# A GpSimd product of one element per partition, ahead of each scatter in the last expert layer

**Profile.** One profiled execution on the slowest core, in us unless ns is written; L12 is line 12 of the kernel. 1 busy time (PEld: TensorE's weight loads), 2 busy tenths in 40 slices (PEclk: granted clock), 3 DMA queues, 4 the chain that ended last, 5 costly groups with the idle time before them and its releaser, 6 DMA issues. The chain is left out here.

```text
span 1950.7 us, 59169 instructions
## 1 busy us (share of the span) xinstructions
PE 1710.7 (88%) x21927; PEld 1414.0 (72%) x21927; DVE 1420.5 (73%) x3326; ACT 937.4 (48%) x2353; POOL 894.0 (46%) x1729
## 2 busy tenths in 40 slices
PE   5999999999978983999699999999999999857740
PEld 4888888888857763999478888878888888634420
DVE  6777777777757885665887888878888888644324
ACT  2111111111137660676567777767777777423320
POOL 3333333333301666566233544445555555547771
PEclk9999999999989995999799999999999999889875
DMA  8900000000030001222433433333334334345537
GB/s 298 158 0 0 0 0 0 0 0 0 0 145 39 23 26 52 66 72 64 124 61 68 81 75 77 75 74 76 78 80 83 79 80 83 87 131 154 154 98 269
DMA packets 312955, 147.80 MB, mean 76 GB/s; under 512 B 205142, under 2 KB 291572, under 8 KB 312308
## 3 DMA queue, kind: packets, MB, share of 16 engines
q1 hardware_dynamic: 300164, 118.58, 25.7%
q0 software_dynamic: 12544, 25.91, 4.1%
HBM read 72.23 MB, written 73.37 MB: 75 GB/s over the span
## 5 line engine op out<-in xcount | busy, mean ns | idle before, releaser
L2333 DVE TENSOR_REDUCE rel_neg_max<-rel_s_ps 128x4 f32<-128x1020 f32 x128 | 156.0, 1219 | 69.4 <-PE rel_s_ps L1734 68.5
L1994 ACT ACTIVATE rel_e<-rel_s_ps,rel_neg_max 128x255 f32<-128x255 f32 x512 | 200.4, 479 | 11.0 <-DVE rel_neg_max L2333 8.4
L535 PE MATMUL tok_main_ps<-tok_w_h,tok_feat_h 128*128 128x512 f32 x512 | 204.7, 400 | 0.9 <-DVE tok_feat_low L99 0.9
L535 PE MATMUL tok_main_ps<-tok_w_h,tok_feat_l 128*128 128x512 f32 x512 | 200.1, 391 | 0.0
L535 PE MATMUL tok_main_ps<-tok_w_l,tok_feat_h 128*128 128x512 f32 x512 | 199.8, 390 | 0.0
L84 POOL TENSOR_TENSOR tok_q_pre<-tok_v_q,tok_v 128x128 f32 (+1 forms) x32 | 39.0, 1219 | 309.0 <-DVE tok_q L274 294.3
L1718 PE MATMUL rel_s_ps<-rel_k_h,rel_q_head_h 128*128 128x256 f32 x512 | 155.6, 304 | 0.0
L1755 PEld LDWEIGHTS rel_t_ps<-all_k_ident,rel_e 128*128 128x128 f32 x1024 | 110.3, 141 | 54.9 <-issue 53.5
L294 DVE TENSOR_TENSOR tok_prod<-tok_main_ps,tok_v 128x1024 f32<-128x1024 f32 x64 | 78.4, 1225 | 96.6 <-PE tok_main_ps L540 96.6
L2183 POOL DMA_INDIRECT x_slots<-rel_x,rel_at x128 | 130.1, 1017 | 38.8 <-issue 33.7
L1718 PE MATMUL rel_s_ps<-rel_k_h,rel_q_head_l 128*128 128x256 f32 x512 | 145.1, 283 | 0.0
(11 more groups left out here) (412 smaller groups left out, 4776.0 us busy)
## 6 DMA issues: line engine op xcount, KB each, us to landing
rel_q_rep<-q_rows SPq DMA_DIRECT2D x256, 64.0 KB
o_rows<-rel_rv SPq DMA_DIRECT2D x256, 64.0 KB
x_slots<-early_zeros SPq DMA_DIRECT2D x16, 520.0 KB, 6.2
exp_x<-x_slots SPq DMA_DIRECT2D x32, 260.0 KB, 3.0
y_rows<-early_zeros SPq DMA_DIRECT2D x16, 512.0 KB, 5.8
final_y<-y_rows SPq DMA_DIRECT2D x16, 512.0 KB, 8.1
exp_x<-x_slots SPq DMA_DIRECT2D x72, 65.0 KB, 1.8
q_rows<-rel_qT SPq DMA_DIRECT2D x64, 64.0 KB
```

What stands on the lines that cost most here:

```text
L535: nc.tensor.matmul(main_ps[s][:, cols], feat[fk][:, s, j, :], w_p[wk][:, j, cols], start=(j == 0 and (fk, wk) == (0, 0)), stop=False)
L1994: last = nc.scalar.activation(e[u % 2][:, n, 0:L], s_ps[u % 2][:, n, 0:L], ACT.Exp, bias=neg_max[u % 2][:, n:n + 1])
L2333: nc.vector.tensor_reduce(neg_max[u % 2][:], s_ps[u % 2][:, :, 0:L], AX.X, ALU.max, negate=True)\
```

**Timings so far.**

| what | value |
|---|---|
| median of 3 executions | 1952.75 us (1952.74 to 1954.95) |
| profiled execution: its own time, and its span | 1952.54 us, 1950.7 us |
| busy, share of the span: PE / DVE / ACT / POOL | 88% / 73% / 48% / 46% |
| first product in the last layer starts at | 1745.7 us |
| last scatter: start, and landing in the chain of waits | 1910.14 us; 2.22 us after its issue |
| 1745 to 1911 us (166 us): busy PE / DVE / ACT / POOL | 102.2 / 56.9 / 52.4 / 129.9 us |

**Reference program.**

```python
def _L1_ffn_ref(x, gate_w, w1, w3, w2, sw1, sw3, sw2):
    ...                                   # E = 64, K = 2, CAP = 256
    buf = jnp.zeros((E, CAP, d), dtype=xf.dtype).at[flat_e, pos].set(x_pairs, mode='drop')
    h = jax.nn.silu(jnp.einsum('ecd,edh->ech', buf, w1)) * jnp.einsum('ecd,edh->ech', buf, w3)
    y = jnp.einsum('ech,ehd->ecd', h, w2)
    valid = (pos < CAP)[:, None]
    y_pairs = jnp.where(valid, y[flat_e, jnp.minimum(pos, CAP - 1)], 0.0)
    routed = (y_pairs.reshape(-1, K, d) * top_scores[..., None].astype(xf.dtype)).sum(axis=1)
    shared = jax.nn.silu(xf @ sw1) * (xf @ sw3) @ sw2
    return (shared + routed).reshape(bs, slen, d)
```

**Patch.** GpSimd's product stands ahead of each of the four scatters of a step instead of ahead of the first alone. It counts `tick_ready` up by one each time, so the waits on that semaphore count four to a step. The waits for `y_v` and `y_a` stay ahead of the first.

```diff
                     n = U * i + j
-                    pool.wait_ge(tick_ready, n + 1)
-                    pool.wait_ge(y_v, n + 1)
-                    pool.wait_ge(y_a, n + 1)
-                    nc.gpsimd.tensor_tensor(tick[:], tick[:], tick[:], ALU.mult).then_inc(tick_ready, 1)
                     for t in range(RT):
+                        pool.wait_ge(tick_ready, RT * n + t + 1)
+                        if t == 0:
+                            pool.wait_ge(y_v, n + 1)
+                            pool.wait_ge(y_a, n + 1)
+                        nc.gpsimd.tensor_tensor(tick[:], tick[:], tick[:], ALU.mult).then_inc(tick_ready, 1)
                         nc.gpsimd.indirect_dma_start(
                             y1_rows[:], bass.IndirectOffsetOnAxis(ap=x[j][:, t, ROW_AT:ROW_AT + 1].bitcast(U32), axis=0),
                             y[j][:, t, :], None).then_inc(y_out[j], 16)
```

**Effect.** Run time went up by 0.6%.

| | before | changed |
|---|---|---|
| median of the executions | 1954.95 us (1952.74 to 1958.21, 11) | 1967.41 us (1959.18 to 1974.22, 10) |
| ratio changed / before | | 1.006, 95% interval 1.0043 to 1.0076 |
| profiled execution: time, span | 1952.54 us, 1950.7 us | 1964.64 us, 1962.8 us |
| scatters of the last layer: first start, last start | 1746.41, 1910.14 us | 1746.52, 1921.19 us |
| mean distance of two scatter starts (127 of them) | 1.289 us | 1.375 us |

The changed kernel is slower. The interval of the ratio is 8 to 15 us of the kernel before. The median lies 1.4 us above the predicted range and 4.7 us above the predicted time.

What follows compares the result with a forecast made beforehand. The prediction took GpSimd's 128 scatters to bound the last expert layer. It added 96 products x 0.10 to 0.11 us, about 10 us, to 1952.75 us, giving 1962.7 us, between 1959.5 and 1966 us.

Steps and rivals of the forecast that it cites:

- What is added between the scatters goes straight into the time.: Last expert layer: the kernel's end waits for the last scatter to land, so time added on GpSimd lengthens the kernel.
- It costs some 0.10 to 0.11 us, not 0.21 plus waits.: Last layer: a product partly fills the 0.30 us gap between scatters; scatter with product 1.37 us against 1.26.
- The added waits should hold nobody up.: Last layer: each added wait is on the previous product, which ended before the previous scatter began, so no delay.
- The dearer case: Last layer: a scatter might start 0.46 us behind its product, as in the earlier layer, not 0.16; taken as unlikely.
- the product falls into the gap for nothing: Last layer: the product hides in the 0.30 us preparing the next scatter, giving 1952.8 us; within 0.2% had chance 0.06.
- The start of the sum: Whole kernel: the time before the change, taken as 1952.75 us.
- The term of the change: Last layer: 96 added products at 0.10 to 0.11 us each, about 10 us.

**Why the direction and the mechanism held, and the predicted time missed.**

**What made the kernel slower.** GpSimd is the bound of the last expert layer: its 128 scatters follow one another, 0.96 us each with 0.30 us between them in which it waits for no other engine, and the kernel's end waits for the last one to land. A product between two scatters stretches their distance from 1.26 us to 1.37 or 1.38 us. With 96 more products, the stretch from first to last scatter start grew from 163.7 to 174.7 us, which is 10.9 us of the 12.1 us by which the two profiled spans differ (1950.7 and 1962.8 us). The runs with other numbers of products bear it out: 32 more gave 3.5 us in that stretch, and 224 more, two ahead of each scatter, gave 28.5 us.

**"What is added between the scatters goes straight into the time."** Right. The last scatter started 11.05 us later, and the end of the span came 12.1 us later. The Trainium skill, "Perfetto Trace Analysis", section "DMA Instruction — SWDGE (GPSIMD)", says that such a DMA's record ends when the last of the cores that write its descriptors is done, not when the data has moved. This trace agrees in that the record ends first: it takes 0.98 us, and the last scatter landed 2.25 us from its start. By that, the 0.98 us is the writing of descriptors on GpSimd. That the transfers don't set the pace is seen without it: a scatter lands later than the next one starts (2.25 against 1.37 us), so they overlap, and the distance grew with each product on GpSimd, to 1.37 us with one and 1.51 us with two.

**"It costs some 0.10 to 0.11 us, not 0.21 plus waits."** Right in kind. It was 10.9 / 96 = 0.114 us. The product took 0.20 us, but the idle time ahead of the scatter fell from 0.30 to 0.16 us. Behind a product the scatter took 0.02 to 0.03 us longer.

**"The added waits should hold nobody up."** Right. With a product ahead of each scatter but without three of four waits and counts, the distance stayed at 1.378 us (1.379 us in the changed kernel beside it) and the time at 1966.2 us against 1967.6 us, with overlapping ranges.

**The dearer case, "a scatter starts 0.46 us behind its product", as in the earlier expert layer.** It did not come: the gap is 0.16 us, except behind the very first product, which had waited for VectorE (0.48 us). **The rival "the product falls into the gap for nothing"** did not come either: 0.14 us of it did, the rest did not.

**What failed: the last step, the sum "1952.75 + 10 = 1962.7 us" with a range of 1959.5 to 1966 us.** The measured median was 1967.4 us. The 4.7 us have three parts.

- The start of the sum: 2.2 us. 1952.75 us, the time of the kernel before, was the median of three executions; eleven gave 1954.95 us, and seventeen on the same chip as the experiments gave 1954.96 us.
- The term of the change: 0.9 us. It was taken as 10 us and measured as 10.9 us; the sum took a value between 96 x 0.10 and 96 x 0.11 us, where the difference of 1.37 and 1.26 us alone gave 10.6 us. The gap ahead of a product, which the sum had at 0.02 us, was 0.03 us.
- The rest: 1.6 us, over 1954.95 + 10.9 = 1965.9 us. It lies outside the row of scatters, and where it comes from stays open. A repeated comparison gave a difference of 12.6 us (interval 10 to 15 us), of which the scatters' stretch accounts for 11.3 us. Where the added waits were left out, the medians differed by 11.2 us and the scatters' stretch by 11.3 us, which leaves nothing.

Two things in the traces, one trace of each program and two of the changed kernel, bear on the rest. The first is a candidate. The stretch from GpSimd's first instruction in the last layer to its first product took 13.1 us in the kernel before and 13.2 us with 32 more products. It took 15.5 and 14.8 us in the changed kernel, 14.4 us without the added waits and 14.6 us with two products ahead of each scatter. In the two traces of the changed kernel and in the one with two products, one issue of a weight load in it took 1.45, 1.51 and 1.18 us instead of 0.43 to 0.47 us. The mean granted clock of TensorE over it was 0.65 in the first two programs and 0.58 to 0.62 in the other four traces. Whether the longer program does this, or it fell so by chance, isn't shown. With 32 more products the medians left 1.7 us over too, and its trace has no longer stretch.

The second is spread. That stretch began between 1730.4 and 1738.1 us, and at 1732.6 us in the kernel before, though nothing ahead of it was edited. From the last scatter's start to the end it took 40.6 to 41.6 us. This is enough to cover the rest, but that it is only spread isn't shown either.

The range was therefore too narrow: it allowed 3 us on either side, while single executions of the kernel before spread over 8.6 us on one chip and those of the changed one over 15 us.

**What to carry to other kernels.**

Where one engine's row of instructions sets the pace, price an added instruction by the distance between the starts of its neighbours with and without it, both of which may already stand in the timeline; its own duration would have been nearly twice too much here (0.20 us against 0.11 us). The price holds for one instruction in a gap: a second in the same gap cost 0.14 us here. Where scatters are the bound, as here, a small instruction that only carries their waits belongs once ahead of a run of them, not ahead of each: 96 more cost 10.9 us. For a difference of half a per cent, take the spread of the base into the range: three executions within 2.2 us of one another say little about where the median of eleven lies.

**What was not expected of the hardware.**

- Two products of 128x1 in a row took 0.34 us together though each record has 0.20 us, so a second one cost 0.14 us.
- A scatter took 983 ns at the median in the changed kernel, where each stands behind a product, and 958 ns in the kernel before, where three of four stand behind another scatter. That is 2.5 us over the layer. No run shows what makes it longer.
- The idle time ahead of a scatter was the same behind two products as behind one, 0.16 us, against 0.30 us behind another scatter.
